# A state-space stage with its matmul operands swapped, and later waits for its stores

## The chip, the core and the metric

One NeuronCore of a Trainium2 chip runs the whole program. The metric is the time of one execution in microseconds (us) on the device, median of the runs shown; lower is better. TensorE (PE in the profile) multiplies, VectorE (DVE), ScalarE (ACT) and GpSimd (POOL) do elementwise work, SyncE (SP) issues most DMAs.

## The reference, cut to what matters

The program is two layers deep. The state-space stage is the first half of the second layer: it takes x1 (8 sequences of 1024 rows, 256 channels), normalises it and adds a linear recurrence with 16 states per channel.

```python
def ssm_scan(u, A_ssm, B_ssm, C_ssm, D_ssm):
    dt = jnp.exp(jnp.linspace(math.log(0.001), math.log(0.1), NSTATE))
    expA = jnp.exp(A_ssm)
    dA = jnp.exp(-expA * dt)
    dB = B_ssm * (1.0 - dA) / expA
    def step(s, u_t):
        s = s * dA + u_t[..., None] * dB
        y = jnp.einsum('bdn,dn->bd', s, C_ssm)
        return (s, y)
    ...
    return jnp.transpose(ys, (1, 0, 2)) + u * D_ssm
```

Here u is rmsnorm(layernorm(x1)) times a scale. The stage's result is xa = layernorm(x1) + ssm_scan(u), with the mean and variance of every row of xa, from which the last stage needs the mean of the squares.

## The kernel before, in words

`build` runs seven phases in three groups, with a barrier of all engines between the groups. The first group is `phase_l0`, `phase_ssm` (lines 557 to 871) and `phase_qkv` (line 1183, the projection, which reads x1 and not xa). xa and its moments are read only in `phase_finish`, in the third group. At the end of a phase every engine finishes its block before the next phase begins.

Rows are 64 tiles (8 sequences `b` of 8 chunks `c`) of 128 steps; channels are d = 64 i + g, with i from 0 to 3 and g from 0 to 63. All of u, 128 steps by 64 tiles by 256 channels, lies in SBUF, so that one channel is a column of 64 elements 1 KB apart. A chunk's output is a Toeplitz product of its 128 inputs plus the state carried in. In order:

- SyncE loads the inputs and x1 into u (L645). POOL makes the two powers for the norms (L697, L699). DVE, ACT and PE build `powers`, the weight of every state at every lag (L790, L719, L795).
- The kernel of each channel by lag: 16 matmuls (L848) with `quad_ones` stationary and 512 lags moving; ACT takes each (L726), DVE adds D at lag 0 (L805) and normalises four tiles of u (L803), SyncE stores each piece to `kpad` in DRAM. The loop alternates these on DVE, so both run abreast.
- Local states: 256 matmuls (L857) with 32 columns of `back` stationary at four column positions, one channel of u (64 elements, 1 KB apart) moving; ACT copies each of eight banks to `state` (L729).
- The scan over 7 chunks: 14 DVE operations on 512 elements 32 bytes apart (L811, L813).
- The main loop over 64 g: SyncE loads a Hankel tile of four channels (L669, 256 KB), POOL reverses it into `toep` (L704), PE does per channel one 128x128 product with 64 moving columns of u (L868) and one 32x128 product with the carried state (L870). ACT copies eight g at a time back into u (L739).
- After the loop x1 is read again: ACT applies the norm (L748), DVE adds u (L824) and takes statistics (L828, L831), SyncE stores xa tile by tile (L677). At the end it stores the moments (L684) and waits for all stores.

The order in the loop is set by the program order of each engine and counted semaphores: `s_t` (Hankel tile in), `s_flip` (tile reversed), `s_y` (channel group done), `s_ye` (output taken).

A matmul of full float32 shows in the trace as two records on PE and two weight loads on PEld.

## Time and profile before

| | us |
|---|---|
| median of 3 runs | 3584.71 (3580.62 to 3585.07) |
| the profiled execution, its own time | 3583.72 |
| its span, first to last instruction | 3581.8 |
| main loop, first to last product | 562.35 to 874.74 |
| last product to first load of the projection | 874.74 to 928.23 |
| mean granted TensorE clock, share of full speed | 0.886 |

PE is busy in 88% of the span, DVE in 59%, ACT in 39%, POOL in 19%. These shares are averages over seven stages with different limits, so the change has to be read in the stage that it touches, roughly 429 to 928 us. Names of tiles carry the phase as prefix (`ssm_`, `qkv_`). In a timeline a row merges records of one kind that follow each other; xN is their number.

### The profile page before, as it was taken

To read this page: it belongs to the slowest core of one execution; us is meant where nothing else is said; L and a number is where in the kernel's file an instruction comes from. 1 tells how busy PE (TensorE), PEld (TensorE's weight loads), DVE (VectorE), ACT (ScalarE), POOL (GpSimd) and SP (SyncE) were. 2 spreads that over 40 slices of the span, in tenths; PEclk is the share of its full clock that TensorE was granted. 3 is DMA by queue.
4 is the path that set the end of the run, shared out by engine and by line. 5 is a ranking of instruction groups with operands and counts; after the bars stand their busy time and mean duration, and the time that the engine had idled before them with its cause. 6 is when DMAs were issued, how large, how long until landed. Compare 5 with 4: busy or idle time off the path is not lost. (4 is left out here: it accounts for less than half of the span.)

```text
span 3581.8 us, 62005 instructions
## 1 busy us (share of the span) xinstructions
PE 3137.6 (88%) x23855; PEld 2440.0 (68%) x23855; DVE 2125.6 (59%) x4155; ACT 1392.2 (39%) x1967; POOL 692.6 (19%) x672
## 2 busy tenths in 40 slices
PE   5999748997298599999999968859999999879997
PEld 4999626886277355555555537759899999868886
DVE  5444341001698588888888838845555665466554
ACT  0211141012233277777777754412222222144544
POOL 1222210110244000000000017710000000065655
PEclk8999865555699699999999988779999999989998
DMA  3000234554477766666666426322221221134444
GB/s 117 25 23 23 71 119 82 54 54 72 155 248 244 124 97 100 104 93 97 100 103 92 76 85 201 125 96 71 72 71 60 71 71 48 45 118 125 119 124 94
DMA packets 307228, 346.38 MB, mean 97 GB/s; under 512 B 92690, under 2 KB 255799, under 8 KB 306704
## 3 DMA queue, kind: packets, MB, share of 16 engines
q1 hardware_dynamic: 284704, 304.81, 37.5%
q0 software_dynamic: 12288, 26.51, 2.8%
q10 hardware_dynamic: 9984, 11.55, 1.0%
q8 instruction: 177, 2.90, 0.4%
q14 instruction: 75, 0.61, 0.1%
HBM read 213.90 MB, written 134.77 MB: 97 GB/s over the span
## 5 line engine op out<-in xcount | busy, mean ns | idle before, releaser
L1656 ACT ACTIVATE at_prob<-at_ring 128x1024 f32<-128x1024 f32 x576 | 574.0, 1024 | 255.0 <-PE at_ring L1800 207.5
L1705 DVE TENSOR_REDUCE at_top_a<-at_ring 128x2 f32<-128x1024 f32 (+1 forms) x448 | 468.2, 1070 | 126.8 <-PE at_ring L1774 74.4
L1027 ACT ACTIVATE moe_act_raw<-moe_h_bank,moe_b 128x512 f32<-128x512 f32 x256 | 176.0, 689 | 525.7 <-PE moe_h_bank L1152 525.1
L1774 PE MATMUL at_ring<-at_k,at_q 48*128 48x512 f32 (+3 forms) x1536 | 316.6, 423 | 29.9 <-DMA at_k<-scratch_parts 24.7
L1820 PE MATMUL at_pv<-at_prob,at_v_a 128*32 128x512 f32 (+3 forms) x3072 | 308.2, 496 | 1.7 <-ACT at_pv_sb L1663 0.9
L1795 PE MATMUL at_ring<-at_q,at_k 50*128 50x512 f32 (+3 forms) x1536 | 299.2, 409 | 9.0 <-DMA at_q<-at_top_row 9.0
L1169 PE MATMUL moe_o_bank<-moe_w_h,moe_act_h 128*128 128x256 f32 x1024 | 292.4, 286 | 0.0
L1170 PE MATMUL moe_o_bank<-moe_w_l,moe_act_h 128*128 128x256 f32 x1024 | 289.7, 283 | 0.0
L1171 PE MATMUL moe_o_bank<-moe_w_h,moe_act_l 128*128 128x256 f32 x1024 | 289.7, 283 | 0.0
L1795 PEld LDWEIGHTS at_ring<-at_q,at_k 50*128 50x128 f32 x1536 | 146.2, 187 | 141.1 <-ACT at_prob L1656 56.6
L1774 PEld LDWEIGHTS at_ring<-at_k,at_q 48*128 48x128 f32 x1536 | 149.6, 191 | 135.6 <-issue 51.8
L824 DVE TENSOR_TENSOR ssm_x_in<-ssm_x_in,ssm_u 128x256 f32<-128x256 f32 x64 | 22.9, 413 | 316.9 <-ACT ssm_x_in L748 316.7
L1150 PE MATMUL moe_h_bank<-moe_ht_h,moe_w_h 128*128 128x512 f32 x512 | 201.6, 394 | 9.8 <-DVE moe_w_l L37 6.1
L1151 PE MATMUL moe_h_bank<-moe_ht_l,moe_w_h 128*128 128x512 f32 x512 | 200.9, 392 | 0.0
L1152 PE MATMUL moe_h_bank<-moe_ht_h,moe_w_l 128*128 128x512 f32 x512 | 200.7, 392 | 0.0
L33 DVE CAST moe_act_h<-moe_act_raw 128x512 fp32r<-128x512 f32 x256 | 109.3, 427 | 148.3 <-ACT moe_act_raw L1027 148.3
L1170 PEld LDWEIGHTS moe_o_bank<-moe_w_l,moe_act_h 128*128 128x128 f32 x1024 | 196.5, 192 | 0.0
L1169 PEld LDWEIGHTS moe_o_bank<-moe_w_h,moe_act_h 128*128 128x128 f32 x1024 | 196.3, 192 | 0.2 <-DVE moe_act_l L37 0.2
L1171 PEld LDWEIGHTS moe_o_bank<-moe_w_h,moe_act_l 128*128 128x128 f32 x1024 | 196.4, 192 | 0.0
L868 PE MATMUL ssm_bank<-ssm_u,ssm_toep 128*128 128x64 f32 x512 | 176.3, 441 | 16.6 <-DVE ssm_state L813 16.6
L1645 POOL COPY at_v_a<-at_v_in 128x512 f32<-128x512 f32 x32 | 19.7, 615 | 820.5 <-DMA at_v_in<-scratch_v 820.5
L37 DVE TENSOR_TENSOR moe_act_l<-moe_act_raw,moe_act_h 128x512 fp32r<-128x512 f32 x256 | 172.6, 685 | 0.0
(315 smaller groups left out, 7173.8 us busy)
## 6 DMA issues: line engine op xcount, KB each, us to landing
scratch_parts<-qkv_part SPq DMA_DIRECT2D x128, 256.0 KB, 2.2
at_q<-scratch_parts SPq DMA_DIRECT2D x192, 128.0 KB, 6.6
at_k<-scratch_parts SPq DMA_DIRECT2D x192, 128.0 KB, 7.2
ssm_hankel<-scratch_kpad SPq DMA_DIRECT2D x64, 256.0 KB, 6.0
scratch_expert_in<-at_zeros SPq DMA_DIRECT2D x32, 512.0 KB, 10.9
moe_xin<-scratch_expert_in SPq DMA_DIRECT2D x32, 512.0 KB, 4.0
scratch_expert_out<-moe_res SPq DMA_DIRECT2D x32, 512.0 KB, 2.9
fin_x<-scratch_x SPq DMA_DIRECT2D x32, 512.0 KB, 5.9
```

The costliest lines, as they stand in the source:

```text
L868: nc.tensor.matmul(out, toep[g % 2][:, i, :], u[:, :, G * i + g], start=True, stop=False)
L1150: nc.tensor.matmul(out, w1_h[w][:, j, fs], ht_h[n][:, j, :], start=(j == 0), stop=False)
L1151: nc.tensor.matmul(out, w1_h[w][:, j, fs], ht_l[n][:, j, :], start=False, stop=False)
L1152: ins = nc.tensor.matmul(out, w1_l[w][:, j, fs], ht_h[n][:, j, :], start=False, stop=(j == 1))
L1169: nc.tensor.matmul(out, act_h[n][:, f, ts], w2_h[w][:, f, :], start=(f == 0), stop=False)
L1170: nc.tensor.matmul(out, act_h[n][:, f, ts], w2_l[w][:, f, :], start=False, stop=False)
L1171: ins = nc.tensor.matmul(out, act_l[n][:, f, ts], w2_h[w][:, f, :], start=False, stop=(f == FC - 1))
L1656: nc.scalar.activation(prob[(NG * k + g) % 3][n][:, :, :], scores, ACT.Exp).then_inc(s_exp, 1)
L1705: ins = nc.vector.tensor_reduce(to[:, qt % 4, :, a], rows[:, :, c:c + width], AX_X, ALU.max, negate=True)
L1774: ins = nc.tensor.matmul(tile[:, 512 * e + c:512 * e + c + width], q_s[v][r, a, qt * P:qt * P + P], k_s[v][r, a, lo:lo + width], start=Tru ...
L1795: ins = nc.tensor.matmul(tile[:, 512 * e + c:512 * e + c + width], k_s[v][r, a, kt * P:(kt + 1) * P], q_s[v][r, a, half * 512 + 512 - widt ...
L1820: ins = nc.tensor.matmul(pv_bank[32 * j:32 * j + 32, c0:], v_a[v][:, kt, j, :], source, start=(kt == 0), stop=(g in (2, 9)), tile_position ...
```

## The change

What it does:

- Time steps and channels swap places in the main loop. It runs over 32 pairs of g. For each pair and each e in 0, 1: one product with the carried state (128 rows by 64 columns) stationary and a `spread` tile of 512 columns moving, then four products with one channel of u (64 columns) stationary and 128 columns of a Hankel tile moving, read backwards with a step of 32 bytes. The two e go to column positions 0 and 64 of the array and to partitions 0 to 63 and 64 to 127 of one bank.
- The Hankel tile holds eight channels interleaved (512 KB a pair, 4 KB a partition) and is read from `kpad` in that layout; the kernel by lag is built by 64 products with 128x128 of `powers` stationary and 4 columns moving, after one for D, and is stored once in pieces of 32 bytes. POOL no longer reverses; it makes two `spread` tiles a pair, in four buffers.
- The result has chunks on partitions, so ACT copies it (`turned`), PE transposes it (four transposes a pair), and DVE adds it onto u.
- The normalised x1 is not read again: DVE multiplies u by `undo`, the reciprocal of the second norm's factor, in place, in the loop.
- u outlives the phase. xa is stored from u after the loop, 16 stores of 512 KB; they are awaited at the end of the projection stage. The moments are still stored and awaited at the end of the phase.
- Statistics: DVE takes mean and variance of 32 tiles, ACT sums the squares of the other 32 (mean written as 0).
- `state` has a first chunk of zeros, and tiles of u are ordered by chunk, then sequence.

```diff
     "moments1": ((P, TILES * 2), F32),
     "z_row": ((D, 32), F32),
-    "kpad": ((D, 2 * P), F32),
+    "kpad": ((D // 8, 2 * P, 8), F32),
...
     c["dt_row"] = np.tile(dt[None], (P, 1))
-    c["lags"] = np.tile(np.arange(P + 1, dtype=np.float32)[None], (P, 1))
+    c["lags"] = np.tile(np.arange(P, -1, -1, dtype=np.float32)[None], (P, 1))
+    c["last_row"] = (step == P - 1).astype(np.float32)[None]
...
+    u = ctx.enter_context(nc.sbuf_tensor("ssm_u", [P, TILES, D], F32))
...
-        state = sb("state", [P, G, B, CH])
+        kern = sb("kern", [P, D])
+        zeros = sb("zeros", [32, 4 * D])
+        state = sb("state", [P, G, CH + 1, B])
...
+        PAIRS, NT, NW, NY = G // 2, 4, 4, 4
+        hankel = [sb(f"hankel{i}", [P, P, 8]) for i in range(NT)]
+        spread = [sb(f"spread{i}", [P, 4, P]) for i in range(NW)]
+        turned = [sb(f"y_rows{i}", [P, 512]) for i in range(2)]
+        squares = [sb(f"squares{i}", [P, D]) for i in range(2)]
...
+        u_bc = u[:, :, :].rearrange("p (c b) h -> p b c h", b=B)
+
+        def slot(t):
+
+            return t % CH * B + t // CH
...
-                sp.dma_start(u[:, b * CH:(b + 1) * CH, :], x1_d[:, b * CH:(b + 1) * CH, :]).then_inc(s_x[b], 16)
+                sp.dma_start(u_bc[:, b, :, :], x1_d[:, b * CH:(b + 1) * CH, :]).then_inc(s_x[b], 16)
...
+            sp.dma_start(kpad[:, P:2 * P, :].rearrange("a x c -> a (x c)"), zeros[:, :]).then_inc(s_z, 16)
+            sp.wait_ge(s_ks, 1)
+            with nc.allow_non_contiguous_dma(reason="the kernel by lag, 32 bytes a piece, once"):
+                sp.dma_start(kpad[:, 0:P, :].rearrange("a x c -> x a c"), kern[:, :].rearrange("x (a c) -> x a c", c=8)).then_inc(s_kz, 16)
...
-            for h in range(2):
-                sp.wait_ge(s_kz[h], 16 * G // 8)
-            for g in range(G):
-                if g >= NT:
-                    sp.wait_ge(s_flip, g - NT + 1)
-                src = bass.AP(kpad.tensor, g * 2 * P, [[1, P], [G * 2 * P, 4], [1, P]])
-                sp.dma_start(hankel[g % NT][:, :, :], src).then_inc(s_t[g % NT], 16)
...
+            sp.wait_ge(s_kz, 16)
+            for p in range(PAIRS):
+                if p >= NT:
+                    sp.wait_ge(s_y, p - NT + 1)
+                src = bass.AP(kpad.tensor, p * 2 * P * 8, [[8, P], [1, P * 8]])
+                sp.dma_start(hankel[p % NT][:, :, :].rearrange("p a c -> p (a c)"), src).then_inc(s_t[p % NT], 16)
+
+            sp.wait_ge(s_xa, PAIRS)
-                n = q % NX
-                sp.wait_ge(s_xa, 4 * q + 4)
-                sp.dma_start(xa_q[q], piece(n)).then_inc(s_out[n], 16)
-                if 1 <= q <= Q - NX:
-                    sp.wait_ge(s_stat, 4 * q)
-                    m = (q - 1) % NX
-                    sp.wait_ge(s_out[m], 16)
-                    sp.dma_start(piece(m), x1_q[q - 1 + NX]).then_inc(s_xr[m], 16)
-            sp.wait_ge(s_stat, 2 * TILES)
+                sp.dma_start(xa_q[q], u_bc[:, q // 2, 4 * (q % 2):4 * (q % 2) + 4, :]).then_inc(s_out, 16)
+            sp.wait_ge(s_stat, TILES + 1)
+            sp.wait_ge(s_sq, TILES // 2)
             sp.dma_start(d["moments_a"].rearrange("p (t k) -> p t k", k=2), mom_out[:, :, :]).then_inc(s_mo, 16)
             sp.wait_ge(s_mo, 16)
-            for n in range(NX):
-                sp.wait_ge(s_out[n], 16 * Q // NX)
-
...
+            nc.gpsimd.memset(state[:, :, 0, :], 0.0).then_inc(s_pst, 1)
             for g in range(G):
-                pool.wait_ge(s_t[g % NT], 16 * (g // NT) + 16)
-                if g >= 2:
-                    pool.wait_ge(s_y, g - 1)
-                nc.gpsimd.tensor_copy(toep[g % 2][:, :, :], hankel[g % NT][:, :, ::-1]).then_inc(s_flip, 1)
+                if g % 16 == 0:
+                    pool.wait_ge(s_pw, g // 16 + 1)
+                if g >= NW:
+                    pool.wait_ge(s_y, g // 2 - 1)
+                nc.gpsimd.tensor_tensor(spread[g % NW][:, :, :], powers[:, g, 0:P].unsqueeze(1).to_broadcast([P, 4, P]),
+                                        quad_ones[:, :].unsqueeze(2).to_broadcast([P, 4, P]), ALU.mult).then_inc(s_sp, 1)
...
-            for m in range(G // 4):
-                act.wait_ge(s_kp, m + 1)
-                if m >= 2:
-                    act.wait_ge(s_kz[m % 2], 16 * (m // 2))
-                nc.scalar.activation(kern[:, m % 2], bank[m % 2][0:4, :].rearrange("p (g t) -> p g t", g=4), ACT.Copy).then_inc(s_ks, 1)
+            act.wait_ge(s_kp, 1)
+            nc.scalar.activation(kern[:, :], bank[0][:, 0:D], ACT.Copy).then_inc(s_ks, 1)
             for m in range(8):
                 act.wait_ge(s_sl, m + 1)
-                nc.scalar.activation(state[:, 8 * m:8 * m + 8], bank[m][:, :].rearrange("p (g b c) -> p g b c", g=8, b=B), ACT.Copy).then_inc(s_sle, 1)
...
-            with act.Fori(0, G // 16) as h:
-                for r in range(2):
-                    act.wait_ge(s_y, 16 * h + 8 * r + 8)
-                    for i in range(4):
-                        uv = u[:, :, G * i:G * i + G].rearrange("p t g -> p g t")
-                        nc.scalar.activation(uv[:, bass.ts(2 * h + r, 8), :], bank[4 * r + i][:, :].rearrange("p (g t) -> p g t", g=8), ACT.Copy).then_inc(s_ye, 1)
+                nc.scalar.activation(state[:, 8 * m:8 * m + 8, 1:, :], bank[m][:, :].rearrange("p (g c b) -> p g c b", g=8, b=B), ACT.Copy).then_inc(s_sle, 1)
+
+            for p in range(PAIRS):
+                act.wait_ge(s_y, p + 1)
+                if p >= 2:
+                    act.wait_ge(s_yt, p - 1)
+                nc.scalar.activation(turned[p % 2][:, :], bank[p % NY][:, :], ACT.Copy).then_inc(s_ye, 1)
+            act.wait_ge(s_xa, PAIRS)
+            for t in range(TILES // 2, TILES):
+                if t >= TILES // 2 + 2:
+                    act.wait_ge(s_sq, t - TILES // 2 - 1)
+                nc.scalar.activation(squares[t % 2][:, :], u[:, slot(t), :], ACT.Square, scale=D ** -0.5, accum_out=mom_out[:, t, 1:2]).then_inc(s_sq, 1)
...
+            nc.vector.reciprocal(undo[:, :].rearrange("p (c b) -> p c b", b=B), rms[:, :].rearrange("p (b c) -> p c b", c=CH)).then_inc(s_xn, 1)
+            dve.wait_ge(s_xn, 1)
             nc.vector.tensor_tensor(rms[:, :], rms[:, :], rstd[:, :], ALU.mult).then_inc(s_dve, 1)
-            nc.vector.scalar_tensor_tensor(bias[:, :], mom[:, :, 0], -1.0, rstd[:, :], ALU.mult, ALU.mult).then_inc(s_bias, 1)
...
-            nc.vector.tensor_tensor(d4[:, :], d4[:, :], s4[:, :], ALU.mult).then_inc(s_dve, 1)
-            dve.wait_ge(s_dve, 12)
-                dve.wait_ge(s_ks, m + 1)
-                nc.vector.tensor_tensor(kern[:, m % 2, :, P - 1], kern[:, m % 2, :, P - 1], d4[:, 4 * m:4 * m + 4], ALU.add).then_inc(s_kd, 1)
+            nc.vector.tensor_tensor(d_row[:, :, :], d_row[:, :, :], s_row_[:, :, :], ALU.mult).then_inc(s_dve, 1)
+            for t in range(TILES):
+                if t % CH == 0:
+                    dve.wait_ge(s_x[t // CH], 16)
+                    dve.wait_ge(s_dve, 4)
+                nc.vector.tensor_scalar(u[:, slot(t), :], u[:, slot(t), :], mom[:, t, 0:1], rms[:, t:t + 1], ALU.subtract, ALU.mult).then_inc(s_u, 1)
             dve.wait_ge(s_act, 4)
...
-                nc.vector.tensor_tensor(carry[:, :, :], state[:, :, :, c - 1], wb, ALU.mult).then_inc(s_scan, 1)
+                nc.vector.tensor_tensor(carry[:, :, :], state[:, :, c, :], wb, ALU.mult).then_inc(s_scan, 1)
                 dve.wait_ge(s_scan, step + 1)
-                nc.vector.tensor_tensor(state[:, :, :, c], state[:, :, :, c], carry[:, :, :], ALU.add).then_inc(s_scan, 1)
+                nc.vector.tensor_tensor(state[:, :, c + 1, :], state[:, :, c + 1, :], carry[:, :, :], ALU.add).then_inc(s_scan, 1)
-            dve.wait_ge(s_ye, G // 2)
+            for p in range(PAIRS):
+                dve.wait_ge(s_y, p + 1)
+                up = u[:, :, :].rearrange("p t (i g) -> p i g t", i=4)[:, :, 2 * p:2 * p + 2, :]
+                for e in range(2):
+                    ins = nc.vector.tensor_tensor(up[:, :, e, :], up[:, :, e, :], undo[:, :].unsqueeze(1).to_broadcast([P, 4, TILES]), ALU.mult)
+                ins.then_inc(s_xn, 1)
+                dve.wait_ge(s_xn, p + 2)
+                dve.wait_ge(s_yt, p + 1)
+                ty = bank[NY + p % NY][:, :].rearrange("p (i e t) -> p i e t", i=4, e=2)
+                for e in range(2):
+                    ins = nc.vector.tensor_tensor(up[:, :, e, :], ty[:, :, e, :], up[:, :, e, :], ALU.add)
+                ins.then_inc(s_xa, 1)
+            dve.wait_ge(s_xa, PAIRS)
+            for t in range(TILES // 2):
+                nc.vector.bn_stats(st[:, t, :], u[:, slot(t), :]).then_inc(s_stat, 1)
+            dve.wait_ge(s_stat, TILES // 2)
+            for t in range(TILES // 2):
                 nc.vector.bn_aggr(mom_out[:, t, :], st[:, t, :]).then_inc(s_stat, 1)
+            nc.vector.memset(mom_out[:, TILES // 2:, 0], 0.0).then_inc(s_stat, 1)
...
-            for m in range(G // 4):
-                pe.wait_ge(s_pw, m // 4 + 1)
-                if m >= 2:
-                    pe.wait_ge(s_ks, m - 1)
-                nc.tensor.matmul(bank[m % 2][0:4, :], quad_ones[:, :], powers[:, 4 * m:4 * m + 4, P - 1::-1], start=True, stop=True).then_inc(s_kp, 1)
+            pe.wait_ge(s_dve, 12)
+            nc.tensor.matmul(bank[0][:, 0:D], last_row[:, :], d_row[:, :, :].rearrange("p g i -> p (g i)"), start=True, stop=False)
+            for g in range(G):
+                if g % 16 == 0:
+                    pe.wait_ge(s_pw, g // 16 + 1)
+                ins = nc.tensor.matmul(bank[0][:, 4 * g:4 * g + 4], powers[:, g, 1:P + 1], quad_ones[:, :], start=False, stop=(g == G - 1))
+            ins.then_inc(s_kp, 1)
...
-            pe.wait_ge(s_pw, 4)
-            for g in range(G):
-                pe.wait_ge(s_flip, g + 1)
+            pe.wait_ge(s_pst, 6)
+
+            def products(p):
+                pe.wait_ge(s_t[p % NT], 16 * (p // NT) + 16)
+                pe.wait_ge(s_sp, 2 * p + 2)
+                if p >= NY:
+                    pe.wait_ge(s_ye, p - NY + 1)
+                out = bank[p % NY]
+                for e in range(2):
+                    nc.tensor.matmul(out[64 * e:64 * e + 64, :], state[:, 2 * p + e, 0:CH, :].rearrange("p c b -> p (c b)"), spread[(2 * p + e) % NW][:, :, ::-1], start=True, stop=False, tile_position=(0, 64 * e))
                 for i in range(4):
-
-                    if g % 8 == 0 and g >= 16:
-                        pe.wait_ge(s_ye, 4 * (g // 8 - 2) + i + 1)
-                    out = bank[4 * (g // 8 % 2) + i][:, (g % 8) * 64:(g % 8) * 64 + 64]
-                    nc.tensor.matmul(out, toep[g % 2][:, i, :], u[:, :, G * i + g], start=True, stop=False)
-                    q = slice(32 * i, 32 * i + 32)
-                    ins = nc.tensor.matmul(out.rearrange("p (b c) -> p b c", b=B)[:, :, 1:CH], powers[q, g, 1:P + 1], state[q, g, :, 0:CH - 1], start=False, stop=True)
+                    for e in range(2):
+                        ins = nc.tensor.matmul(out[64 * e:64 * e + 64, i * P:(i + 1) * P], u[:, :, G * i + 2 * p + e], hankel[p % NT][:, ::-1, 4 * e + i], start=False, stop=(i == 3), tile_position=(0, 64 * e))
                 ins.then_inc(s_y, 1)
+            def turn(p):
+                pe.wait_ge(s_ye, p + 1)
+                if p >= NY:
+                    pe.wait_ge(s_xa, p - NY + 1)
+                for i in range(4):
+                    ins = nc.tensor.transpose(bank[NY + p % NY][:, i * P:(i + 1) * P], turned[p % 2][:, i * P:(i + 1) * P], ident[:, :])
+                ins.then_inc(s_yt, 1)
+
+            for p in range(PAIRS):
+                products(p)
+                if p >= 1:
+                    turn(p - 1)
+            turn(PAIRS - 1)
...
                 sp.wait_ge(s_vo[n], 16 * Q // 2)
             for a in range(4):
                 sp.wait_ge(s_po[a], 32 * Q)
+            sp.wait_ge(d["xa_stored"], 16 * Q)
```

## Rows read from the trace of the kernel before

**Rows 1.** stretches: us; PE, PEld, DVE, ACT, POOL busy; PEclk; DMA share; GB/s

```profile
450.00:492.00 42.00, 7.36 (x12) 1.47 (x12) 20.99 (x25) 15.99 (x10) 8.76 (x1) 0.51 0.53 192
514.00:546.00 32.00, 30.51 (x512) 29.24 (x512) 0.34 (x2) 21.67 (x7) 5.53 (x2) 0.95 0.30 52
...
600.00:700.00 100.00, 100.00 (x330) 81.75 (x329) 0.00 (x0) 10.84 (x12) 12.90 (x21) 0.50 0.58 54
```

**Rows 2.** timeline of PE from 485 to 575 us, and the last product

```profile
514.31 12.91 PE L857 MATMUL ssm_bank<-ssm_u,ssm_back 128*32 128x64 f32 x215 [2.19 <-DVE ssm_u L803]
...
562.35 0.69 PE L868 MATMUL ssm_bank<-ssm_u,ssm_toep 128*128 128x64 f32 x2 [16.59 <-DVE ssm_state L813]
562.97 0.67 PE L870 MATMUL ssm_bank<-ssm_state,ssm_powers 32*128 32x56 f32 x2
...
874.07 0.67 PE L870 MATMUL ssm_bank<-ssm_state,ssm_powers 32*128 32x56 f32 x2
```

**Rows 3.** timeline of DVE: last scaling, then first and last scan step

```profile
483.12 8.96 DVE L795 TENSOR_TENSOR ssm_powers<-ssm_powers,ssm_c_t 128x2064 f32<-128x2064 f32 x4 [10.51 <-ACT ssm_powers L719]
...
546.84 1.07 DVE L811 TENSOR_TENSOR ssm_carry<-ssm_state,ssm_w 128x512 f32<-128x512 f32 x1 [32.50 <-ACT ssm_state L729]
...
561.22 1.07 DVE L813 TENSOR_TENSOR ssm_state<-ssm_state,ssm_carry 128x512 f32<-128x512 f32 x1
```

**Rows 4.** timeline of PE, 128x128 weights for 8 columns

```profile
2179.57 1.95 PE L2319 MATMUL gt_lg_bank<-gt_w_gate,gt_h_t 128*128 128x8 f32 x16 [0.38 <-ACT gt_h_t L2144]
...
2192.12 3.42 PE L2319 MATMUL gt_lg_bank<-gt_w_gate,gt_h_t 128*128 128x8 f32 x16
```

**Rows 5.** stretches as in rows 1, inside those two groups

```profile
2179.60:2181.50 1.90, 1.90 (x17) 1.90 (x18) 1.68 (x16) 1.90 (x5) 1.62 (x2) 1.00 0.99 325
2192.20:2195.50 3.30, 3.30 (x18) 3.30 (x17) 1.23 (x9) 3.04 (x6) 3.00 (x3) 0.50 0.45 151
```

**Rows 6.** groups of DVE kept apart by shape, whole span

```profile
L37 DVE TENSOR_TENSOR qkv_part<-qkv_t_bank,qkv_part 128x512 fp32r<-128x512 f32 x64 | 43.4, 680 | 10.9 <-ACT qkv_part L1339 10.9
L1378 DVE TENSOR_TENSOR qkv_sw<-qkv_qk_bank,qkv_rope_s 128x256 f32<-128x256 f32 x64 | 26.2, 409 | 0.0
```

**Rows 7.** timeline of PE: four strips of 512 columns; four products of 128

```profile
1506.06 1.06 PE L1820 MATMUL at_pv<-at_prob,at_v_a 128*32 128x512 f32 x8
...
204.53 1.06 PE L503 MATMUL l_bank<-l_xn_t,l_g_qk 128*128 128x128 f32 x8
```

**Rows 8.** stretches of line L857 alone, PE and PEld busy, PEclk

```profile
515.30:518.60 3.30, 3.30 (x63) 3.30 (x59) 0.50 0.31 30
...
530.00:545.00 15.00, 14.56 (x257) 14.07 (x251) 1.00 0.19 32
```

**Rows 9.** timeline of ACT and POOL while PE runs L857

```profile
518.42 9.25 ACT L729 ACTIVATE ssm_state<-ssm_bank 128x512 f32<-128x512 f32 x3 [4.72 <-PE ssm_bank L857]
...
522.17 5.53 POOL L704 COPY ssm_toep<-ssm_hankel 128x512 f32<-128x512 f32 x2 [63.41 <-DMA ssm_hankel<-scratch_kpad]
...
567.44 0.61 POOL L704 COPY ssm_toep<-ssm_hankel 128x512 f32<-128x512 f32 x1 [39.74 <-PE ssm_bank L870]
```

**Rows 10.** groups of POOL kept apart by shape, whole span

```profile
L1315 POOL TENSOR_TENSOR qkv_rot<-qkv_ca,qkv_sw 128x512 f32<-128x512 f32 x64 | 82.1, 1283 | 129.7 <-DVE qkv_sw L1379 129.7
L2483 POOL TENSOR_TENSOR fin_s<-fin_xin,fin_b 128x256 f32<-128x256 f32 x64 | 67.4, 1081 | 112.6 <-DMA out_dram<-fin_s 112.6
L257 POOL TENSOR_TENSOR l_x_all<-l_x_all,l_sg 128x256 f32 x48 | 34.8, 726 | 151.0 <-DVE l_sg L431 151.0
```

**Rows 11.** groups of instructions from 425 to 925 us

```profile
L748 ACT ACTIVATE ssm_x_in<-ssm_x_in,ssm_bias,ssm_rstd 128x256 f32<-128x256 f32 x64 | 32.0, 585 | 5.3 <-DMA ssm_x_in<-scratch_x 5.3
```

**Rows 12.** timeline of SyncE: store of moments, first load of the projection

```profile
926.26 0.34 SPq L684 DMA_DIRECT2D scratch_moments_a<-ssm_mom_out  x1
...
928.23 0.35 SPq L1258 DMA_DIRECT2D qkv_ident<-in_ident  x1
```

**Rows 13.** the stretch in which x1 is loaded: PEclk, DMA share, GB/s

```profile
437.00:455.00 18.00, 0.50 1.08 348
```

More of the change, by code:

```diff
@@ L741, in _ @@
-            act.wait_ge(s_bias, 1)
-            with act.Fori(0, Q // NX) as h:
-                for n in range(NX):
-                    act.wait_ge(s_xr[n], 16 * h + 16)
-                    for j in range(4):
-                        t = 4 * (NX * h + n) + j
-                        xt = x_in[:, n, j * D:(j + 1) * D]
-                        nc.scalar.activation(xt, xt, ACT.Identity, bias=bias[:, bass.ds(t, 1)], scale=rstd[:, bass.ds(t, 1)]).then_inc(s_xn, 1)
+                nc.scalar.activation(state[:, 8 * m:8 * m + 8, 1:, :], bank[m][:, :].rearrange("p (g c b) -> p g c b", g=8, b=B), ACT.Copy).then_inc(s_sle, 1)
@@ L829, in _ @@
-            dve.wait_ge(s_stat, TILES)
-            for t in range(TILES):
+            for p in range(PAIRS):
[10 more added lines that the diff above has]
+                ins.then_inc(s_xa, 1)
```

67 lines of the change are left out of this document (18 added, 49 removed).

## The prediction

> **What bounds the kernel now.** I read the busy time by stretch first, then the timeline of PE, then that of the other engines around it. From 600 to 700 us PE is busy in all 100 us at a granted clock of 0.50, 1.2 GHz, and DVE does nothing [rows 1]. A product on L868 starts at 562.35 and the one on L870 at 562.97: 0.61 us for each of 512 matmuls, 312.4 us until 874.74 [rows 2]. These are small ones: 64 or 56 columns move against 128 columns of weights. PE alone is the bound of this loop. Before it, in order, stand the scaling of `powers`, which DVE ends at 492.08 [rows 3], the local states from 514.31 [rows 2] and a scan of 14 DVE steps from 546.84 to 562.29 [rows 3]. Behind it 51.5 us pass before the moments are stored, and the projection's first load is issued at 928.23 [rows 12].
>
> **The kernel by lag.** 16 matmuls on L848 go, 65 come. The new ones wait on PE for the product of D and the scale, which DVE does behind the scaling, so from about 492.5. Sixteen records with 128x128 weights and 8 columns take 1.95 us at full clock and 3.42 us at half [rows 4, 5]; less the tail of one record, 0.112 and 0.213 a record. 64 matmuls of two records cost 14.3 or 27.3 us. The one for D moves 256 columns, at most 0.9 us. PE was busy 7.4 of the 42 us before, at a clock of 0.53 [rows 1], and 4 columns a load are little work, so I take half clock: the table is ready at 520.7, ACT's copy of 256 columns adds 0.5 (L748's 0.585 bounds it [rows 11]), and the local states start at 521.2 and not at 514.31: **+6.9 us**. At full clock DVE's 64 normalisations, still about 22 us, end later than the table, so the bounds are 0 and +6.9. SyncE's store in 32-byte pieces and the first four Hankel loads have 40 us until the loop wants them, behind the local states and the scan. The same cover hides POOL's first four spreads and its memset, and the reciprocal on DVE costs 0.2. If that store took over 35 us, it would show here.
>
> **Local states and scan.** The states are the same 256 matmuls. The scan reads 8 neighbours at a time in place of single elements 32 bytes apart. A step on 512 elements takes 1.07 us now [rows 3]; 512 contiguous ones take 0.680 and runs of 8 at 256 elements 0.409 [rows 6], so 0.138 plus 1.06 ns an element, with no charge for the runs. 14 steps by 0.385: **-5.4 us** (bounds 0 and -5.5).
>
> **The loop, PE.** A pair of g needs two products of 512 columns, eight of 128 columns, and four transposes. Four column strips with 512 moving columns each, eight records, take 1.06 us, two rounds of 0.43 and a tail, at full clock [rows 7]: strips of different columns run side by side. Eight records of 128 columns take 1.06 us with the tail, 0.11 each [rows 7]. Side by side and without friction a pair is 0.86 + 8 x 0.11 + 4 x 0.11 = 2.2 us.
>
> There is friction. L857 also has four strips, but its moving operand steps 1 KB an element. 257 records in 15.0 us, 58 ns for 64 elements, at full clock, and 63 in 3.3 us, 52 ns, at half [rows 8]. The rate does not follow the clock and is no faster than one strip alone: about one element a nanosecond for all strips together. While it runs, other engines stand still: three copies of ACT take 9.25 us, and two of POOL 5.53 us, where one takes 0.61 later [rows 9]. In the new loop the Hankel columns step 32 bytes and u, now weights, 1 KB. If 32 bytes count as much as 1 KB (on DVE a 32-byte step cost 1.07 against 0.68 us), 16 records of 128 take 1.87 us, and 16 weight loads of 64 another 0.93 if they share the same way in: 1.9 to 2.8 where 0.9 was. With both, PE needs 4.1 us a pair; without the loads 3.2. Changing twice a pair between half and whole array may add 0.4: the 0.61 of a matmul in the old loop, which changes at every one, is 0.18 above two records of 0.213 [rows 2, 4].
>
> The Trainium skill (SBUF — State Buffer, the section on the DMA port swizzle) says that every access to a new 16-byte line pays, and that two hits on a line are wanted; by that the Hankel operand pays in full. The same skill (TensorEngine Tiling (Array Packing), Performance Considerations) recommends just this swap with column tiling for up to twofold speed; by that alone the pair would be 2.2 us. L857's rate goes with the first.
>
> **The loop, the others.** POOL makes two spreads of 512 elements: 1.283 us each by L1315 [rows 10], 2.6 a pair. DVE does four operations of 256 elements, 1 KB apart; by the step of the scan that is 1.82 ns an element, 0.60 each, 2.4 a pair plus waits. Two of them read two SBUF operands. POOL's L2483 with such neighbours takes 1.081 where L257 takes 0.726 for as many elements [rows 10]. If each shuts the other out, POOL's 2.6 and DVE's two products of 1.2 queue: 3.8 a pair. POOL may run two pairs ahead of PE at most, and its wait on `s_y` has only the next spreads behind it. ACT's copy of a pair is at most two of L748's, 1.2 us. A Hankel load of 512 KB takes 1.5 us at 348 GB/s [rows 13], three ahead: hidden, even past the small table loads.
>
> The Trainium skill (SBUF — State Buffer, Who interferes with whom) says that PE and ACT never wait for anyone in SBUF; by that rule ACT's copies would not stretch, and here the trace disagrees, 9.25 us for three. It also says that DVE with two SBUF inputs and a POOL instruction that reads SBUF lock each other out; with that the 1.081 agrees.
>
> I take **4.2 us a pair**: PE's 4.1 and POOL with DVE at 3.8 lie close, and each hand-over costs something. The ends are 2.7 (POOL alone, plus waits) and 6.6 (below). The clock: I expect full for most of it, since 512 or 128 columns stream for each load, where the old loop, at 0.50 throughout, moved 64 between two loads of 128. 32 x 4.2 = 134.4 against 312.4: **-178.0 us**.
>
> **After the loop.** ACT's last copy 0.6, the transposes 0.5, two DVE additions and waits 1.6: 2.7 us. Then 8.4 MB of stores at the 348 GB/s of the load of x1 [rows 13]: 24.1. The moments go to the same queue behind them, and SyncE waits for them, so the stores are in effect awaited before the projection, with 2.0 for the last hop [rows 12] and 2 for the tail of the stores: 30.8. ACT's 32 squares at 0.585 are 18.7, and DVE's 32 statistics at 0.41 are 13.1, hidden behind the stores; if reading out ACT's sum doubled its time, 37.4 + 4.7 = 42 would show, and if the moments did not queue, 24. Before it was 53.5. **-22.7 us**, bounds -29 and -11. What the late wait at the projection's end saves is nothing in my sum: by then the stores are long done.
>
> Sum against the profiled execution, 3583.7 us (span 3581.8): +6.9 - 5.4 - 178.0 - 22.7 = 3384.5. The median of the runs is 1.0 above it: **3385**.
>
> **Rivals.**
> - Light loop, 0.22: the 32-byte step is free on PE, DVE and POOL don't collide, POOL's 2.7 us bounds. For it: L1315 is never stretched beside a busy DVE. Against: L857. 48 us less: 3337.
> - Half clock throughout, 0.16: 1.7 + 2.8 + 0.9 = 5.4 us a pair. For it: the loop starts after 10 us of an idle PE, and the old one stayed at 0.50 for 312 us. 3424.
> - The swap doesn't do what it says, 0.09: the two halves of the array take turns. 1.7 + 2.8 + 0.4 = 4.9 to 5.0 us: 3411.
> - Starved and locked, 0.07: POOL and DVE advance only while PE isn't in its stepped part, 2.8 + 3.8 = 6.6 us. For it: the 5.53 us. Against: two strips ask for half of what four do. 3462.
> - Slower, 0.03: every spread is stretched as the copies were, to 5.5 us, since PE's stepped reads hold SBUF whenever POOL works. Two a pair, 11 us, 352 us: 3603. It decides from 10.4 us a pair on, where the loop loses the 21 us that the rest gives as well. Against: PE itself then waits for POOL and leaves SBUF free.
>
> **How the numbers follow.** The forecast, 3.6 to 4.7 us a pair, 3365 to 3405, has 0.42. A measurement of this kernel can tell about 0.2%, 7 us. Only the last rival is slower, 0.03; a result within 7 us of none has 0.01; faster 0.96. The range takes in all but that rival: from 2.7 us with the table at full clock, 3330, to 6.6 us, 3462. I set 3325 to 3462.
>
> **What would show it.** Right: local states from about 521; scan steps of 0.69 us; a pair 4.2 us from one first record of 512 columns to the next; PEclk near 1.0 there; spreads above 1.28 us; moments issued about 27 us after the loop and landing with the last store. Wrong: pairs at 2.7 us with POOL always busy, PEclk 0.50 in the loop, a second strip's record starting only when the first ends, ACT's squares still running when the stores are done, or PE waiting for a Hankel load.

## The result and the profile after

The change takes 3364.1 us (median; 3362.2 to 3369.6) where the kernel before takes 3584.9 beside it: ratio 0.9388, 95% interval 0.9371 to 0.9404. I had said 3385. The profiled execution has a span of 3362.9 us against 3581.8, 218.9 less.

Four stretches of the changed kernel: the kernel table, the local states, the loop, the stores (columns as in [rows 1]).

```profile
496.00:525.00 29.00, 28.53 (x130) 27.88 (x130) 21.87 (x65) 0.00 (x0) 21.72 (x2) 0.50 0.01 1
526.00:553.00 27.00, 27.00 (x509) 26.57 (x502) 0.00 (x0) 17.04 (x7) 0.00 (x0) 0.95 0.31 85
...
600.00:650.00 50.00, 50.00 (x339) 35.47 (x336) 41.22 (x58) 8.37 (x14) 28.95 (x28) 1.00 0.43 148
690.00:710.00 20.00, 0.00 (x0) 0.00 (x0) 6.34 (x46) 6.40 (x33) 0.00 (x0) 0.50 1.01 329
```

In the loop PE is busy all the time, as before, but at a granted clock of 1.00 where [rows 1] have 0.50, and DVE, which did nothing there, now works 41 of 50 us. One pair in the timeline of all engines:

```profile
600.40 2.08 POOL L699 TENSOR_TENSOR ssm_spread<-ssm_powers,ssm_quad_ones 128x512 f32<-128x512 f32 x2 [1.50 <-PE ssm_bank L860]
...
600.81 1.08 PE L857 MATMUL ssm_bank<-ssm_spread,ssm_state 128*64 128x512 f32 x4
600.99 1.39 DVE L809 TENSOR_TENSOR ssm_u<-ssm_bank,ssm_u 128x256 f32<-128x256 f32 x2 [0.37 <-PE ssm_bank L868]
...
601.72 2.15 PE L860 MATMUL ssm_bank<-ssm_hankel,ssm_u 128*64 128x128 f32 x16
...
602.29 1.41 DVE L803 TENSOR_TENSOR ssm_u<-ssm_u,ssm_undo 128x256 f32<-128x256 f32 x2
...
603.80 0.66 PE L868 MATMUL ssm_bank<-ssm_ident,ssm_y_rows 128*128 128x128 f32 x4
...
604.38 1.08 PE L857 MATMUL ssm_bank<-ssm_spread,ssm_state 128*64 128x512 f32 x4
```

Each duration holds the tail of its last record, so read the starts: from 600.81 to 601.72 the spread products, 0.91 us; to 603.80 the sixteen short records, 2.08; to 604.38 the transposes, 0.58. Together 3.57 us a pair, on PE alone: DVE and POOL both wait for PE, for 0.37 and 1.50 us. The first pair starts at 564.40, the last short records end at 678.92: 114.5 us for the loop, where [rows 2] give 312.4.

PE's timeline ahead of the loop, then DVE, POOL and again DVE at the end of the scaling:

```profile
497.59 27.47 PE L835 MATMUL ssm_bank<-ssm_quad_ones,ssm_powers 128*128 128x4 f32 x128
525.62 27.83 PE L845 MATMUL ssm_bank<-ssm_u,ssm_back 128*32 128x64 f32 x512 [0.57 <-ACT ssm_kern L719]
564.40 1.98 PE L857 MATMUL ssm_bank<-ssm_spread,ssm_state 128*64 128x512 f32 x4 [10.94 <-DVE ssm_state L796]
```

```profile
484.50 10.65 DVE L781 TENSOR_TENSOR ssm_powers<-ssm_powers,ssm_c_t 128x2064 f32<-128x2064 f32 x4 [10.13 <-ACT ssm_powers L715]
486.89 30.84 POOL L699 TENSOR_TENSOR ssm_spread<-ssm_powers,ssm_quad_ones 128x512 f32<-128x512 f32 x4 [26.34 <-DVE ssm_powers L781]
...
495.07 1.25 DVE L783 TENSOR_TENSOR ssm_d_row<-ssm_d_row,ssm_s_row 1x256 f32<-1x256 f32 x1
...
554.22 0.69 DVE L794 TENSOR_TENSOR ssm_carry<-ssm_state,ssm_w 128x512 f32<-128x512 f32 x1 [36.36 <-ACT ssm_state L722]
```

The table takes 27.47 us at half clock, as reckoned. But it starts late: beside POOL's first spreads DVE's scaling takes 10.65 us and not 8.96 [rows 3], and the product of the D row 1.25. A scan step takes 0.69 us.

POOL's row shows its first four spreads as one. Apart they take 3.04, 3.10, 3.10 and 21.71 us, where one takes 1.04 in the loop. Line 699's record (least, median and longest in ns), then DVE's normalisations of u:

```profile
L699 POOL TENSOR_TENSOR ssm_spread<-ssm_powers,ssm_quad_ones x64: 1040/1058/21713, 486.9 to 672.9; 128x512 f32<-128x512 f32 x64
```

```profile
496.25 21.61 DVE L788 TENSOR_SCALAR ssm_u<-ssm_u,ssm_mom,ssm_rms 128x256 f32<-128x256 f32 x64
```

The fourth spread starts at 496.02, while the D row's product is still under way, and ends at 517.73; the last of the 64 normalisations ends at 517.86. The loop wants it only at 564, so its own delay costs nothing.

Behind the loop, SyncE's timeline, then DVE's and ACT's, then PE's first work of the projection:

```profile
683.53 20.14 SPq L677 DMA_DIRECT2D scratch_xa<-ssm_u  x16
703.77 1.30 SPq L680 DMA_DIRECT2D scratch_moments_a<-ssm_mom_out  x1
710.36 0.35 SPq L1262 DMA_DIRECT2D qkv_ident<-in_ident  x1
```

```profile
683.53 10.55 DVE L813 BATCH_NORM_STATS2 ssm_st<-ssm_u 128x6 f32<-128x256 f32 x32
694.12 2.22 DVE L816 BATCH_NORM_AGGREGATE ssm_mom_out<-ssm_st 128x2 f32<-128x6 f32 x32
```

```profile
683.53 0.42 ACT L733 ACTIVATE ssm_squares<-ssm_u 128x256 f32<-128x256 f32 x1 [3.98 <-DVE ssm_u L809]
683.86 0.18 ACT L733 ACTIVATION_READ_ACCUMULATOR ssm_squares<-ssm_u 128x1 f32 x1
683.95 0.40 ACT L733 ACTIVATE ssm_squares<-ssm_u 128x256 f32<-128x256 f32 x1
```

```profile
735.50 1.94 PE L1422 MATMUL qkv_ht_bank<-qkv_ident,qkv_hn 128*128 128x128 f32 x8 [55.24 <-DVE qkv_w_l L37]
```

The moments are ready at 696.4, but SyncE is still busy issuing the sixteen stores until 703.7, and the moments, issued behind them, take 6.2 us to land. From the last product to the projection's first load it is 31.4 us (53.5 before).

Term by term against the profile of before: the loop starts 2.05 us later, it is 197.9 shorter, what follows is 22.1 shorter. That makes 217.9 of the 218.9. About 1.4 of the 2.05 has nothing to do with the change: ScalarE starts its work on `back`, ahead of every edit, at 475.53 here and at 474.16 before, and between 473.4 and 477.5 in the runs below.

### The profile page after: what moved, and what is told of

Its sections match the earlier page's. It is cut to its first block and busy times, and to the rows that moved or that the text cites. A ratio compares the mean times of both kernels' runs of the same rounds, so it can differ in the third digit from the quotient of the medians.

```text
span 3362.9 us, 61306 instructions
## 1 busy us (share of the span) xinstructions
PE 2946.4 (88%) x23697; PEld 2289.1 (68%) x23697; DVE 2183.4 (65%) x4140; ACT 1350.2 (40%) x1952; POOL 742.3 (22%) x673
## 5 line engine op out<-in xcount | busy, mean ns | idle before, releaser
L1710 DVE TENSOR_REDUCE at_top_b<-at_ring 128x2 f32<-128x768 f32 (+1 forms) x192 | 154.4, 860 | 7.9 <-PE at_ring L1785 7.9
```

The lines of the kernel that those rows point to most:

```text
L1710: ins = nc.vector.tensor_reduce(to[:, qt % 4, :, a], rows[:, :, c:c + width], AX_X, ALU.max, negate=True)
```

## The experiments

The question was why a pair takes 3.57 us and not 4.2, what would bound the loop next, and what the edits outside the loop are worth. The edits are against the changed kernel. Profiles whose stage ends at the same time differ by some 4 us at the end (spans of 3362.9 and 3359.0 us with the first transposition of the projection at 735.50 and 735.73). So small gains are read as the time from ScalarE's start on `back` to that transposition, called stage time below, 259.97 us in the change, and from the ratios. Experiments 1 to 4 and 7 are one run each, 1 to 4 beside a kernel before of 3578.0 us.

**1. The Hankel operand contiguous.** It takes other elements than the sum needs, with the same number of columns.

```diff
-hankel[p % NT][:, ::-1, 4 * e + i]
+hankel[p % NT][:, 16 * (4 * e + i):16 * (4 * e + i) + 16, :].rearrange("p a c -> p (a c)")
```

> The eight short products of a pair read 128 neighbouring elements of the Hankel tile in place of 128 elements 32 bytes apart (other lags are multiplied; the work is the same in number and size). In the changed kernel a pair takes 3.57 us, of which 16 records on L860 take 2.07. Theory A, the stepped moving operand holds them up: the 16 records fall to about 0.9 us, a pair to 2.4 of PE, and then DVE at about 3.0 us a pair bounds the loop. Theory B, the stepped weights (u, 1 KB apart) hold them up: unchanged, 3.57 us a pair. Theory C, a weight load of float32 in a column strip cannot be hidden behind 128 columns whatever the step: unchanged.

3362.3 us. PE early in the loop, and after it has filled the four banks ahead of DVE; then the groups of DVE and POOL from 620 to 660 us:

```profile
601.21 1.08 PE L857 MATMUL ssm_bank<-ssm_spread,ssm_state 128*64 128x512 f32 x4
602.11 1.31 PE L860 MATMUL ssm_bank<-ssm_hankel,ssm_u 128*64 128x128 f32 x16
603.36 0.66 PE L868 MATMUL ssm_bank<-ssm_ident,ssm_y_rows 128*128 128x128 f32 x4
603.95 1.08 PE L857 MATMUL ssm_bank<-ssm_spread,ssm_state 128*64 128x512 f32 x4
...
640.77 0.63 PE L868 MATMUL ssm_bank<-ssm_ident,ssm_y_rows 128*128 128x128 f32 x4 [1.09 <-DVE ssm_u L809]
```

```profile
L803 DVE TENSOR_TENSOR ssm_u<-ssm_u,ssm_undo 128x256 f32<-128x256 f32 x23 | 27.9, 1297 | 0.0
L699 POOL TENSOR_TENSOR ssm_spread<-ssm_powers,ssm_quad_ones 128x512 f32<-128x512 f32 x23 | 27.5, 1218 | 14.4 <-PE ssm_bank L860 14.4
```

The stretch from 615 to 663 us, columns as in [rows 1]:

```profile
615.00:663.00 48.00, 36.35 (x316) 25.74 (x314) 47.55 (x53) 7.76 (x13) 30.37 (x26) 1.00 0.35 121
```

The short records fall from 2.08 to 1.25 us and the pair to 2.74, up to 612 us. From 615 to 663 a pair takes 3.68: DVE is busy for 47.6 of the 48 us, and PE waits for its additions. DVE's products now take 1.30 us beside a spread of 1.22 (0.90 and 1.06 in the change). Counted from the stage's start, the last product comes 12 us earlier, but DVE is pairs behind: its statistics end only 4.1 us earlier, and the stage time is 255.9, also 4.1 less.

**2. The weights contiguous.** `u` is replaced by 64 neighbouring elements of `powers`.

```diff
-u[:, :, G * i + 2 * p + e]
+powers[:, 2 * p + e, 16 * i:16 * i + 64]
```

> The eight short products of a pair take 64 neighbouring elements of the powers table as weights in place of a channel of u 1 KB apart (so u does not enter the product; number and size of the work are the same). Theory A (moving operand): unchanged, 16 records in 2.07 us, a pair 3.57 us. Theory B (weights): 16 records in about 0.9 us, the loop then bounded by DVE near 3.0 us a pair. Theory C: unchanged.

3361.5 us. A pair takes 3.50 us, PE all busy, the short records 2.00: the step of 1 KB in the weight loads costs 0.08 us a pair. The stage time is 257.4, 2.5 less, so what PE saves here the loop saves (32 times 0.07 is 2.4).

**3. Both contiguous**, the two edits above together.

> Both edits at once: neighbouring elements as moving operand and as weights. Theory A and theory B: 16 records in about 0.9 us. If each step costs a part, this run alone reaches it. Theory C: 2.07 us as before, for no step is left. The time of the loop is then DVE's, about 3.0 us a pair, and DVE's products at 0.7 us each may shrink if PE's stepped reads had slowed them.

3359.9 us. The pair is 2.47 us, with 0.97 for the short records, until DVE bounds it at about 3.5 from 597 us on:

```profile
579.44 1.08 PE L857 MATMUL ssm_bank<-ssm_spread,ssm_state 128*64 128x512 f32 x4
580.35 1.04 PE L860 MATMUL ssm_bank<-ssm_hankel,ssm_powers 128*64 128x128 f32 x16
581.32 0.66 PE L868 MATMUL ssm_bank<-ssm_ident,ssm_y_rows 128*128 128x128 f32 x4
```

The step of the weights is worth 0.08 us while the columns move slowly, and 0.27 (2.74 to 2.47) when they don't: the loads go on beside the moving columns and hide there. The Trainium skill (SBUF — State Buffer, the section on the DMA port swizzle) says that every new 16-byte line is paid for; for the moving operand the trace agrees, 2.08 against 1.25 us.

**4. Both products of a pair on one strip.** Rows 64 to 127 of the bank get nothing new; all products of both `e` accumulate in rows 0 to 63.

```diff
...
-nc.tensor.matmul(out[64 * e:64 * e + 64, i * P:(i + 1) * P], u[:, :, G * i + 2 * p + e], hankel[p % NT][:, ::-1, 4 * e + i], start=False, stop=(i == 3), tile_position=(0, 64 * e))
+nc.tensor.matmul(out[0:64, i * P:(i + 1) * P], u[:, :, G * i + 2 * p + e], hankel[p % NT][:, ::-1, 4 * e + i], start=False, stop=(i == 3 and e == 1), tile_position=(0, 0))
```

> Both halves of a pair go to column position 0 and partitions 0 to 63, so the second half's sums fall on the first's. If the two strips run side by side in the changed kernel and each is held up by itself, the products now take their time one after another: 16 records at 0.24 us, 3.8 us, the spread products 1.7 us, a pair about 6.1 us, the whole kernel about 81 us longer, 3445. If the strips share one way into SBUF at about one element a nanosecond (my prediction), 16 records still take about 2.1 us, for a single strip then goes at full rate: a pair about 4.5 us, 30 us longer, 3394.

3449.5 us. A pair on PE:

```profile
603.71 1.93 PE L857 MATMUL ssm_bank<-ssm_spread,ssm_state 128*64 128x512 f32 x4
605.47 3.99 PE L860 MATMUL ssm_bank<-ssm_hankel,ssm_u 128*64 128x128 f32 x16
609.40 0.66 PE L868 MATMUL ssm_bank<-ssm_ident,ssm_y_rows 128*128 128x128 f32 x4
609.98 1.93 PE L857 MATMUL ssm_bank<-ssm_spread,ssm_state 128*64 128x512 f32 x4
```

3.93 us for the same sixteen records, 0.25 each, and 6.28 a pair. If the strips shared one way for stepped elements, this would have been 2.08 again. Each strip is held up by itself, and two side by side cost what one does. That the halves take turns falls too. What holds four strips with a step of 1 KB at 58 ns a record [rows 8], 54 in the change (27.83 us for 512), stays open.

**5. Steps of 16 bytes.** The table in memory, the tile and the transfers hold four channels side by side instead of eight; the operand is the same.

```diff
-src = bass.AP(kpad.tensor, p * 2 * P * 8, [[8, P], [1, P * 8]])
+src = bass.AP(kpad.tensor, 2 * p * 2 * P * 4, [[4, P], [2 * P * 4, 2], [1, P * 4]])
```

> The table in memory and the Hankel operand hold four channels side by side instead of eight, so the moving operand is read in steps of 16 bytes instead of 32; the transfers then come in runs of 2 KB instead of 4 KB, and the whole result is unchanged. Contiguous, the sixteen records of a pair took 1.25 us, at 32 bytes 2.07 us. Theory A1, the cost grows with the bytes that a step passes over: about 1.5 to 1.7 us for the sixteen records, a pair at 3.1 to 3.2 us, the loop 12 to 14 us shorter, and some 6 us less for the kernel (ratio 0.936 to 0.938 where the change has 0.9388, since part of every gain ahead of the projection was given back behind it). Theory A2, every step other than the contiguous one costs the same: 2.07 us again, pairs of 3.57 us, no change. Rival: the shorter runs make the transfers the bound; then the products wait for the Hankel tile and a pair takes longer than 3.57 us.

3376.2 us, ratio 0.9429 (0.9414 to 0.9445): slower than the change. In the loop a pair takes 3.51 us, so halving the step brings 0.07: it is stepping that costs, hardly how far. By the rule of the Trainium skill (SBUF — State Buffer, the section on the DMA port swizzle) every element takes a new 16-byte line at either step, and this trace agrees, 3.51 against 3.57 us. The time goes elsewhere. The DMA issue of the kernel table, of this kernel and of the changed one, then PE's wait:

```profile
scratch_kpad<-ssm_kern SPq DMA_DIRECT2D x1, 128.0 KB, 28.7
```

```profile
scratch_kpad<-ssm_kern SPq DMA_DIRECT2D x1, 128.0 KB, 4.5
```

```profile
552.64 14.66 PE L845 MATMUL ssm_bank<-ssm_u,ssm_back 128*32 128x64 f32 x260 [10.38 <-issue]
```

The same 128 KB take 28.7 us in pieces of 16 bytes and 4.5 in pieces of 32. While they run, PE stands for 12.4 us in the local states with nothing to wait for that the profile shows ("issue"); they end at 567.3 where 553.5 stood. PE goes on at 552.6, as the store lands (issued at 524.3, 28.7 us). What holds PE was not tried. One candidate is its own instructions: from 524 to 553.2 us the DMA queue of kind "instruction" moved 1 packet, in the changed kernel from 525 to 554 it moved 4.

**6. The spreads on ScalarE.** GpSimd zeroes the four tiles once, ScalarE copies the four diagonal blocks.

```diff
-nc.gpsimd.tensor_tensor(spread[g % NW][:, :, :], powers[:, g, 0:P].unsqueeze(1).to_broadcast([P, 4, P]), quad_ones[:, :].unsqueeze(2).to_broadcast([P, 4, P]), ALU.mult)
+for i in range(4):
+    q = slice(32 * i, 32 * i + 32)
+    ins = nc.scalar.activation(spread[g % NW][q, i, :], powers[q, g, 0:P], ACT.Copy)
```

> GpSimd only zeroes the four spread tiles once; ScalarE fills the four diagonal blocks (32 partitions by 128) of each, eight short copies a pair. The result is unchanged. Expected by the reading that TensorE alone bounds the loop: pairs stay at 3.55 to 3.6 us although VectorE's work of a pair falls from 2.9 us to about 2.3 to 2.6 us; ScalarE goes to about 2.2 us a pair. The only gain is ahead of the loop: the first group of scalings, 10.65 us beside GpSimd, goes back to 8.9 to 9.0 us, the product of the D row from 1.25 us to 0.3 to 0.5 us, and the local states start 2 to 3 us earlier, so 3361 to 3363 us. Rival: VectorE held up by GpSimd also holds up the loop; then pairs fall below 3.4 us and the loop is 5 us or more shorter.

3360.4 us, ratio 0.9383 (0.9368 to 0.9399). The stretch from 600 to 650 us, columns as in [rows 1]:

```profile
600.00:650.00 50.00, 50.00 (x337) 35.38 (x337) 41.18 (x56) 43.81 (x126) 0.00 (x0) 1.00 0.43 148
```

Pairs stay at 3.58. But DVE's work didn't fall as I had expected, it is busy for 41.2 us as in the change (products 0.88 us, 0.90 there), so this run does not test whether DVE bounds the loop. That PE does is read from PE, busy in all 50 us, and from experiments 2 and 4, where the pair follows PE's work. Ahead of the loop, DVE's timeline:

```profile
483.59 8.97 DVE L791 TENSOR_TENSOR ssm_powers<-ssm_powers,ssm_c_t 128x2064 f32<-128x2064 f32 x4 [10.25 <-ACT ssm_powers L710]
492.48 0.41 DVE L793 TENSOR_TENSOR ssm_d_row<-ssm_d_row,ssm_s_row 1x256 f32<-1x256 f32 x1
```

The two DVE steps are back at the times I had reckoned with, and the local states start at 522.2, within 1.0 of my 521.2. POOL was the delay in these two. The stage time is 256.9, 3.1 less; at the end the ratio can't be told from the change's.

**7. The same with the Hankel operand contiguous** (again other elements than the sum needs).

> The spreads on ScalarE as in the run before, and the Hankel operand read contiguously (which takes other elements than the sum needs). With GpSimd's spreads this operand left VectorE as the bound, at 3.2 to 3.3 us a pair, with its two products at 1.2 us each beside GpSimd. If that is GpSimd and VectorE holding each other up, the products fall to 0.6 to 0.9 us each, VectorE to 2.6 to 3.1 us a pair, and TensorE's 2.7 us or VectorE bound at 2.75 to 3.1 us. If the products take 1.2 us by themselves, a pair stays at 3.2 to 3.3 us.

3352.9 us. Groups from 600 to 650 us:

```profile
L719 ACT ACTIVATE ssm_spread<-ssm_powers 32x128 f32<-32x128 f32 x124 | 39.3, 317 | 1.8
L813 DVE TENSOR_TENSOR ssm_u<-ssm_u,ssm_undo 128x256 f32<-128x256 f32 x32 | 28.0, 921 | 0.0
```

A pair takes 3.28 us (3.68 in experiment 1). DVE's products are at 0.92 again without POOL, so of the 1.30 POOL makes 0.38; but ACT is now busy for 47.8 of 50 us and DVE for 46.2, and I had expected 3.1 at most. The short copies took 0.32 us where I had reckoned 0.2. PE stands for 7.3 of the 50 us before the spread products, whose operand ACT makes, while DVE waits 3.6 us for PE: ACT is the likely bound, which was not tried. The stage time is 247.6, 12.3 less, and the span is 11.9 shorter: in this one run nearly all of the gain reaches the end.

**8. The table early.** The product of the D row stands ahead of the four scalings of `powers`.

```diff
+nc.vector.tensor_tensor(d_row[:, :, :], d_row[:, :, :], s_row_[:, :, :], ALU.mult).then_inc(s_dve, 1)
 for m in range(4):
...
-nc.vector.tensor_tensor(d_row[:, :, :], d_row[:, :, :], s_row_[:, :, :], ALU.mult).then_inc(s_dve, 1)
```

> The product of D and the scale moves ahead of the building of powers on DVE, so PE can begin the 64 products of the table after the first quarter of powers, at about 486 and not 496.5 us. My theory: the wait behind DVE is what starts the table late, PE stays at half clock, the table is done at about 514.5, and the local states begin when both it and DVE's normalisation (ends 517.8 in the changed kernel) are done: 518 in place of 525.6, about 7.5 us less, 3357. Rival: DVE's normalisation is pushed later by other work and nothing is won; same time.

3361.2 us, ratio 0.9374 (0.9358 to 0.9390). The table starts at 488.78 (497.59 in the change) and the local states at 519.25, held now by DVE's normalisations. The stage time is 252.0, 8.0 less, near the 7.5 that I had expected. At the end only about 3 us of it is left, and the ratio's interval overlaps the change's. Where the rest goes is not shown.

**9. The stores awaited in the stage, not at the projection's end.**

```diff
 sp.wait_ge(s_mo, 16)
+sp.wait_ge(s_out, 16 * Q)
...
-sp.wait_ge(d["xa_stored"], 16 * Q)
```

> The wait for the stores of xa goes back from the end of the projection stage to the end of the state-space stage, behind the wait for the moments. My theory: the moments queue behind the stores anyway, so all stores have landed when theirs does: no change within 0.2%, first load of the projection again at 710.4 us. Rival: the deferral saves the last hop of the stores, 2 us or more.

3359.8 us, ratio 0.9374 (0.9359 to 0.9390); the projection's first load at 710.8, the stage time 259.7. The late wait is worth nothing that can be seen.

**10. The moments deferred too**, stored from ScalarE's queue, their wait at the projection's end; `mom_out` moves out of the stage's memory.

```diff
+act.dma_start(d["moments_a"].rearrange("p (t k) -> p t k", k=2), mom_out[:, :, :]).then_inc(s_mo, 16)
...
-sp.wait_ge(s_mo, 16)
...
+sp.wait_ge(d["moments_a_stored"], 16)
```

> The moments are stored by ScalarE's queue as soon as they are made, and their wait too stands at the end of the projection stage, so nothing of the tail is awaited ahead of the projection. With SyncE issuing its sixteen stores until 703.7 us, the projection's first load is issued at 704 to 706 us instead of 710.4. Theory: the moments' landing of 6 us behind the stores is what is saved at most, and it is given back in part, since the first load queues behind the same stores: the projection's first transposition moves by 3 to 6 us, the kernel by 2 to 4 us (3360 to 3362). Rival, the load's landing is set by the stores ahead of it: the projection's first transposition stays at 735.5 us, within 1 us.

3362.7 us, ratio 0.9395 (0.9379 to 0.9410). The first load comes at 702.7, 7.7 us earlier, of which the loop's end accounts for 1.5. But it takes 6.2 us to land instead of 1.7, and PE's idle time until the first transposition is 53.3 us instead of 55.2: the data queue behind the stores all the same. The stage time is 257.9, 2.1 less, and in the ratio nothing is left.

**11. All statistics on VectorE**, the squares on ScalarE gone.

```diff
-for t in range(TILES // 2):
+for t in range(TILES):
     nc.vector.bn_stats(st[:, t, :], u[:, slot(t), :]).then_inc(s_stat, 1)
```

> DVE takes the statistics of all 64 tiles, ACT none. 64 at 0.33 us and 64 at 0.07 give 25.5 us from 683.5, so the moments are stored at about 709 where the last store is issued at 703.7 and lands at about 708. My theory: the halves on ACT are worth about 5 us less 0.4 (the moments then land 1.6 us after 709.5, where they land at about 708.5 now): 2 to 5 us longer, 3366 to 3369. Rival: hidden behind the stores, no change; or the 32 tiles on DVE cost their full 12.8 us.

3367.4 us, ratio 0.9393 (0.9378 to 0.9409). Counted from the first store the moments are issued at 25.4 us instead of 20.2, but the first load comes at 27.3 instead of 26.8, since it then follows the moments by 1.9 us and not by 6.6. The stage time is 260.1. The half on ScalarE can't be told from no change.

**12. Three edits together**: 6, 8 and 10.

> The change with the three correct edits together: the spreads filled by ScalarE, the D row's product ahead of the powers so that the kernel table can start, and the moments stored from ScalarE's queue with their wait at the end of the projection. The table starts at 488 to 489 us and ends at 516 to 517, the scalings end at 513 to 514, so the local states start at 517 us (525.6 in the change), the loop at 555 to 556 us (564.4), its pairs stay at 3.55 to 3.6 us because TensorE alone sets them, and from the last product to the projection's first transposition it is 53 to 54 us instead of 55.5. That puts the projection's first transposition 10 to 11 us earlier, at 725 us. If all of it lasts to the end, the time is 3353 to 3355 us (ratio 0.936); single edits of 4 to 6 us kept between 1 and 5 us of it at the end, so if the same part is lost, 3356 to 3360.

3352.8 us (3349.0 to 3353.8), ratio 0.9360 (0.9347 to 0.9374). PE's timeline:

```profile
487.63 27.47 PE L845 MATMUL ssm_bank<-ssm_quad_ones,ssm_powers 128*128 128x4 f32 x128 [21.71 <-DVE ssm_powers L792]
515.66 27.83 PE L855 MATMUL ssm_bank<-ssm_u,ssm_back 128*32 128x64 f32 x512 [0.56 <-ACT ssm_kern L723]
554.42 1.98 PE L867 MATMUL ssm_bank<-ssm_spread,ssm_state 128*64 128x512 f32 x4 [10.93 <-DVE ssm_state L806]
```

The local states start 10 us earlier than in the change, and pairs stay at 3.57. The stage time is 246.4, 13.6 less; the three single edits had 3.1, 8.0 and 2.1. This version beats both kernels: its slowest run, 3353.8, lies below the fastest of the change, 3362.2.

## Why the prediction was right, and where it was not

In its main step the prediction was right: PE goes from small matmuls at half clock to wide ones at full clock on two strips, and stays the bound. The time came 21 us below mine, inside the range, and one microsecond below the band of the likeliest case. Nearly all of it is one term, with a reason that was wrong; elsewhere the total came near because misses cancelled.

- **A pair, 4.2 us forecast, 3.57 measured.** Taken over 32 pairs this is 20 us. Of the parts of 4.1, the spread products are 0.91 (0.86), the transposes 0.58 (0.44). The short products are 2.08 where I took 2.8: 1.87 for the moving columns and 0.93 for the weight loads. The first part was about right, the second did not exist: experiment 2 gives 0.08. I had added the loads "if they share the same way in", and my reason was that L857's four strips together move one element a nanosecond [rows 8]. Experiment 4 shows that two strips don't share here; the number for the moving columns came out near for another reason than mine. That a change between half and whole array may cost 0.4 did not show beyond those 0.14. With both operands contiguous (experiment 3) PE's pair is 2.47 us, where I had 2.2 without friction. The band's upper end, 3405, lies 4 us above what 4.7 us a pair gives.
- **POOL and DVE, 3.8 forecast as a second bound.** In experiment 1 a pair took 3.68, but that this is near 3.8 is luck. I had put POOL's two spreads, 2.6, in one queue with two products of 0.60. The spreads take 1.06 in the change, below the 1.28 that I had named as a sign of being right. They did not queue: one after another, two spreads and two products of experiment 1 would be 5.0 us. There DVE is busy for 47.6 of 48 us and POOL for 30.4, so DVE bounds with its own four operations, the products stretched to 1.30, the additions 0.71. DVE's operations were priced too low: without POOL the products still take 0.88 to 0.92 and the additions 0.73. In the change DVE is busy for 41 of 50 us and PE for all. The hand-over cost that I put on top, 0.1, is not there.
- **The start of the local states, +6.9 forecast, +11.3 measured.** Half clock and 27.3 us were right. I had named POOL's first spreads as covered work; they were, but they slowed DVE ahead of the table, by 1.7 us in the scaling and 0.8 in the D row. Experiment 6 shows these two. Another 1.4 us is a later start of the scaling (484.50, before 483.12), scatter that the stage brings along. Of the states' own time, which I had left as it was, 3.9 us came back: from their start to the first scan step it is 28.6 us (32.5 before). Why was not tried. That the two misses, 4.4 and 3.9, nearly cancel is luck. The clock of 0.53 that I read from [rows 1] was 0.51, 0.53 is the DMA share; the choice stays the same.
- **The scan, -5.4:** 0.69 us a step, and the loop starts 10.2 us behind its first step instead of 15.5. Right.
- **After the loop, 30.8 us forecast, 31.4 measured.** The moments do wait behind the stores, and the late wait brings nothing (experiment 9). But two terms are off and cancel: from the last product to the first store it is 4.6 us where I had 2.7, and from there to the first load 26.8 where I had 28.1. The moments are issued 24.9 us after the loop, not 27.
- **Rivals.** The light loop falls with the step, which is not free (experiment 1). Half clock falls by the clock of 1.00. Taking turns falls by experiment 4. Starved and locked, and with it the slower rival: beside PE's stepped reads of 32 bytes a spread takes 1.04 us and each of ACT's 32 copies 0.60. POOL is slowed ahead of the loop, to 3.1 us a spread beside DVE's scaling and 21.7 beside its normalisations. ACT's copies stretch in the local states in the change too, to between 1.5 and 3.3 us, while POOL does nothing, and the last one, when PE has ended, takes 0.60; what holds them is not shown.

## What to carry to other kernels

A stepped operand is to be priced by its place: here the moving one cost two thirds more per record, at 16 bytes as at 32, and the weights' step was hidden by the columns that move meanwhile. Before shortening the bound's work, look at how busy the next engine is while it waits: here 41 of 50 us, so 0.83 us less on PE for each of 32 pairs gave 4.1 us instead of 27. And an engine put to early work "in the shadow" still slows its neighbours: four spreads on GpSimd cost the table 2.5 us.
